# Four recurrent and modulated layers on one core: the order of E's row loads, and the place of the propagated product

**Trace summary.** One profiled execution on the slowest core, in us unless ns is written; L12 is line 12 of the kernel. 1 busy time (PEld: TensorE's weight loads), 2 busy tenths in 40 slices (PEclk: granted clock), 3 DMA queues, 4 the chain that ended last, 5 costly groups with the idle time before them and its releaser, 6 DMA issues.

```text
span 733.3 us, 24966 instructions
## 1 busy us (share of the span) xinstructions
PE 709.4 (97%) x10580; PEld 669.7 (91%) x10580; DVE 502.8 (69%) x1185; ACT 426.1 (58%) x1085; POOL 386.5 (53%) x486
## 2 busy tenths in 40 slices
PE   9999999699899999999999999999999999999995
PEld 8999997244799999999999999999999999999994
DVE  3686642663477777777777777777777777777774
ACT  2336435600366666666666766666666666666663
POOL 1400092001166666666676766767666666666664
PEclk9999999899999999999999999999999999999999
DMA  9964535254301010101010110101010110100010
GB/s 365 392 219 159 158 130 177 97 188 169 118 17 46 24 46 16 46 16 49 22 45 24 38 46 24 46 17 46 17 53 16 46 43 20 46 2 32 2 38 23
DMA packets 44239, 56.40 MB, mean 77 GB/s; under 512 B 2912, under 2 KB 36448, under 8 KB 43104
## 3 DMA queue, kind: packets, MB, share of 16 engines
q1 hardware_dynamic: 43552, 53.75, 20.7%
q10 hardware_dynamic: 576, 1.06, 0.4%
HBM read 29.63 MB, written 25.17 MB: 75 GB/s over the span
## 4 chain that ended last, share of the span: by engine, by line
PE 88%; DMA 4%; DVE 3%; ACT 2%; POOL 1%; issue 1%; SPq 0%; ACTq 0%; POOLq 0%; DVEq 0%
PE bank L688 88%; ACT bank L417 2%; DMA w1T<-in_w 2%; DMA x_rows<-X 1%; DVE h_hi L595 1%; DVE h_lo L622 1%; DVE p_state L595 1%; DMA E<-x_rows 1%; ACT outT L417 0%; POOL x_lo L385 0%; SPq L248 0%; SPq L239 0%; POOL w1sq L321 0%; POOLq L41 0%; POOL X L378 0%
## 5 line engine op out<-in xcount | busy, mean ns | idle before, releaser
L688 PE MATMUL bank<-x_hi,W_hi 128*128 128x128 f16 x1536 | 219.5, 219 | 4.0 <-POOL x_lo L385 2.6
L688 PE MATMUL bank<-x_hi,W_lo 128*128 128x128 f16 x1536 | 219.5, 219 | 0.0
L688 PE MATMUL bank<-h_hi,W_hi 128*128 128x128 f16 x1340 | 185.7, 219 | 0.8
L688 PE MATMUL bank<-h_hi,W_lo 128*128 128x128 f16 x1340 | 185.6, 219 | 0.0
L688 PEld LDWEIGHTS bank<-x_hi,W_hi 128*128 128x128 f16 x1536 | 150.2, 98 | 5.5 <-POOL x_lo L385 3.0
L688 PEld LDWEIGHTS bank<-x_hi,W_lo 128*128 128x128 f16 x1536 | 150.3, 98 | 0.0
L688 PE MATMUL bank<-x_lo,W_hi 128*128 128x128 f16 x1536 | 148.4, 219 | 0.0
L417 ACT ACTIVATE bank<-bank,small,undo_sum 128x128 f32<-128x128 f32 x286 | 106.2, 429 | 69.7 <-PE bank L688 68.8
L688 PEld LDWEIGHTS bank<-h_hi,W_hi 128*128 128x128 f16 x1340 | 130.7, 98 | 3.4 <-DVE h_hi L595 3.4
L688 PE MATMUL bank<-h_lo,W_hi 128*128 128x128 f16 x1340 | 129.6, 219 | 3.5 <-DVE h_lo L622 3.5
L688 PEld LDWEIGHTS bank<-h_hi,W_lo 128*128 128x128 f16 x1340 | 131.1, 98 | 0.0
(11 more groups left out here) (89 smaller groups left out, 1291.0 us busy)
## 6 DMA issues: line engine op xcount, KB each, us to landing
l_rows<-mod SPq DMA_DIRECT2D x32, 256.0 KB, 2.0
L1T<-l_rows SPq DMA_DIRECT2D x64, 128.0 KB, 2.1
x_rows<-X SPq DMA_DIRECT2D x30, 256.0 KB, 3.0
E<-x_rows SPq DMA_DIRECT2D x30, 256.0 KB
out_x<-X SPq DMA_DIRECT2D x15, 512.0 KB, 2.6
X<-in_x SPq DMA_DIRECT2D x3, 2048.0 KB, 26.0
E<-in_w SPq DMA_DIRECT2D x1, 1792.0 KB, 17.3
E<-in_w SPq DMA_DIRECT2D x1, 1536.0 KB, 13.8
```

The costliest lines, as they stand in the source:

```text
L688: return nc.tensor.matmul(dst, lhsT, rhs, start=start, stop=True, skip_group_check=True)
```

**Old kernel.**

| what | value |
|---|---|
| median of three executions | 735.91 us (734.73 to 736.75) |
| the profiled execution's own time | 735.19 us |
| its span | 733.3 us |
| TensorE busy, matmul / weight load | 97% / 91% of the span |
| VectorE, ScalarE, GpSimd busy | 69%, 58%, 53% |
| chain that ended last | TensorE 88%, DMA 4%, VectorE 3%, ScalarE 2% |
| first 16 modulated products, TensorE | 122.34 us, taking 7.03 us |
| the other 112, from the chain | 135.53 us, taking 51.03 us |
| granted clock 122.30 to 129.40, 129.40 to 135.50, 135.50 to 141.00, 141.00 to 150.00 | 1.00, 0.89, 0.50, 1.00 |
| one part of 12 matmuls in a scan step | 0.67 us (218.08 to 218.75) |
| tanh of the propagated state, ScalarE, in one step | starts 219.67 us, takes 0.78 us |

**Task.**

```
x = x + rnn(x, cond)          # h = tanh(h @ Wh + x_t @ Wx + b), 64 steps
x = x + modulated(x, cond)    # E = x.reshape(b, 256, 64) ; (w * cond, normalised) @ E ; reshape back
x = x + gru(x, cond)          # z, r = sigmoid(..), cand = tanh(..), h_new = (1-z) h + z cand
                              # next step starts from tanh(h_new @ Wp + bp) when (t+1) % 4 == 0, t < 63
x = x + latent(x, cond)       # hid, out = sigmoid(..); h = out h + (1-out) tanh(x Wx + hid (h Wh) ..)
```

**Modification.** Each group's load of E is issued right after the group's own store has landed, before the next group's store, instead of one group later. The first step of the last group is stored ahead of the wait for group 14. Of the last group's four row loads, three are issued by ScalarE after the first scan, and one by SyncE. In the last scans the propagated product stands before `reset_input(t + 1)` instead of behind it, and its tanh on ScalarE before the copy to float16 of the third layer's result instead of behind it.

```diff
+        def load_last_rows(engine, j):
+            t = T - GROUP + j
+            at = 64 * (j // 2) + 32 + 16 * (j % 2) + 3
+            engine.wait_ge(last_stored[j], 32)
+            engine.dma_start(E[at:at + 13:4, 1, :], x1_rows[4 * t:4 * t + 4, :]).then_inc(e_second, 16)
...
             for g in range(last):
                 store_x1(GROUP * g, GROUP, x1_stored[g % 4])
-                if g >= 1:
-                    if g == 9:
-                        sp.wait_ge(w_lo_ready, CHUNKS)
-                    wait_stored(g - 1)
-                    load_e(g - 1, e_first if g <= 8 else e_second)
-            store_x1(GROUP * last, 1, last_stored[0])
-            wait_stored(last - 1)
-            load_e(last - 1, e_second)
-            store_x1(GROUP * last + 1, 1, last_stored[1])
-            store_x1(GROUP * last + 2, 1, last_stored[2])
-            load_e_step(0)
-            load_e_step(1)
-            store_x1(GROUP * last + 3, 1, last_stored[3])
-            load_e_step(2)
-            load_e_step(3)
+                if g == last - 1:
+                    store_x1(GROUP * last, 1, last_stored[0])
+                if g == 8:
+                    sp.wait_ge(w_lo_ready, CHUNKS)
+                wait_stored(g)
+                load_e(g, e_first if g < 8 else e_second)
+            for j in range(1, GROUP):
+                store_x1(GROUP * last + j, 1, last_stored[j])
+            load_last_rows(sp, GROUP - 1)
...
# ScalarE, after the first scan
+            for j in range(GROUP - 1):
+                load_last_rows(act, j)
+
             act.wait_ge(scales_ready, 2)
...
# ScalarE, last scans
                 if t < T:
-                    act.wait_ge(x3_ready, t + 1)
-                    nc.scalar.activation(x3_hi[:, t % 2, :], flat(X[:, t, :, :]), ACT.Copy).then_inc(x3_hi_ready, 1)
                     if props(t):
                         act.wait_ge(p_sum, nth_prop(t))
                         gate(pT, P_ps, ACT.Tanh, SP, bp, p_ready)
+                    act.wait_ge(x3_ready, t + 1)
+                    nc.scalar.activation(x3_hi[:, t % 2, :], flat(X[:, t, :, :]), ACT.Copy).then_inc(x3_hi_ready, 1)
...
# TensorE, last scans
-                if t + 1 < T:
-                    reset_input(t + 1)
                 if t < T and props(t):
                     pe.wait_ge(prop_hi, nth_prop(t))
                     part(P_ps, block_at(P0), h2_hi, h2_lo, 0, 8, True)
                     pe.wait_ge(prop_lo, nth_prop(t))
                     part(P_ps, block_at(P0), h2_hi, h2_lo, 8, 12).then_inc(p_sum, 1)
+                if t + 1 < T:
+                    reset_input(t + 1)
                 if t + 1 < T:
                     update_input(t + 1)
                     candidate_input(t + 1)
```

**After the run.** New time over old: 1.0109, so slower.

The changed kernel takes 743.37 us (median of four executions, 742.81 to 745.12) against 735.71 us for the kernel before (four executions). The ratio is 1.0109, 95% interval 1.0097 to 1.0122: about 8 us slower, where 724.3 us was forecast.

The account below looks back on a forecast made before the run. TensorE's waiting was taken to set the end in both changed stages, its queue being full elsewhere. Gains of 3.9 + 1.8 + 6.9 = 12.6 us off 735.9, one held back for collisions, gave 724.3 us, range 721.5 to 728.5.

Parts of the forecast that it names:

- SyncE is free at about 123.4: End of the first scan: with three row loads on ScalarE's queue, SyncE could issue the last store at 123.6, not 127.43.
- The tail of the scan: Start of the modulated products: last store lands 3.6 us after issue, load 3.7; TensorE restarts near 131.6, 3.9 us earlier.
- The clock: 112 products after TensorE's wait for E: granted clock holds instead of falling to 0.50; 49.2 us instead of 51.0, 1.8 gained.
- The moved product: 15 scan steps with propagation: waits for the propagated state shrink, new waits subtracted; net 0.46 us a step, 6.9 in all.
- The way to a slower kernel: Propagated product and later split input stall TensorE all 15 steps, 0.8 us a step beyond savings; about 748 us; slower 0.02.

**Why the prediction was wrong.**

The prediction was 724.3 us, 721.5 to 728.5; the changed kernel takes 743.37 us, 1.1% slower than before, not 1.5% faster.

**The main cause.** The change lets each group's load of E wait for the store just issued, before the next group may be stored. One round of store, landing and load then takes SyncE 7.27 us, and the first scan finishes a group every 7.15 us. The first load of E can be issued only at 37 us, and the next store, now behind it, goes out at 38.44 us, 14 us after its X was complete. At that pace SyncE never makes this up: group 14 is stored at 132.96 us instead of 116.78, and TensorE starts the second half of the modulated products at 152.24 us instead of 135.53. With this order alone undone, and all else of the change kept, the kernel took 726.83 us, 16.5 us less, and TensorE restarted at 134.33 us.

**Why a round is so long.** Of 7.27 us the store's landing takes 5.1, where it took 3.0 before. The store is issued right behind the two loads, in the same queue, and half of its packets pass only when the loads' packets end. With the loads cut to a quarter of their rows, so that three quarters of E were left out, the stores landed in 2.8 us and a round took 4.93 us. With the old order up to group 4, so that only 1.8 us of delay was left, the rounds still took 7.46 us and the time was 732.35 us: the long round does not come from the delay, it only preserves it.

**The step that failed: "SyncE is free at about 123.4".** The prediction read the tail of the scan, 116 to 136 us, in the trace before, and took for granted that SyncE would come to the last store on time, as it did there. In the changed kernel the landing of the last store begins at 143.81 us; the prediction had the store issued at 123.6. SyncE came on time before because the old order issues a store without waiting for the landing of the one just issued. It had group 1's store out at 24.02 us, and it worked off what delay there was, 8 us with group 2, between 39 and 52 us. The diff removes just that: the wait in the loop is now for the store one line above. The timeline of SyncE before, read from 15 us on, shows the first load standing at 37.58 us, when the X of groups 1 and 2 has long been complete, and so what the old order was for.

**The tail of the scan, forecast at 3.9 us.** With three of the last row loads on ScalarE, the last store and the last load were to follow the scan at once, and TensorE to restart at 131.6 us. With the loop's order undone the restart came at 134.33 us, 1.2 us earlier than before and not 3.9. Store and load were taken at the durations that they had before, 3.6 and 3.7 us from their issue. There the last store landed 4.9 us after its issue and the last load after 4.80. The loads that ScalarE issued from 123.74 to 128.40 us were under way at the same time; that these slowed them is not shown.

**The clock, forecast at 1.8 us.** TensorE's wait for E was to shrink from 6.15 to 2.3 us, and the granted clock to hold behind it. In the changed kernel the wait is 22.7 us, and the clock stands at 0.50 from 152.2 to 155.0 us. With the loop's order undone a wait of 4.7 us was left, and the 112 products took 50.79 us, almost the 51.03 of before. They took 48.33 us only where no matmul waited for E, with the loads cut to a quarter and three quarters of E zeros, in one execution: 2.7 us less than before, where 1.8 was forecast. A wait of 2.3 us at this place never came about, so whether the clock would have held there stays open.

**The moved product, forecast at 6.9 us.** Mechanism and sign were right. TensorE's waits for the propagated state, 9.4 us over 15 steps, are gone, and from the 112 products to the end of the span the changed kernel is 8.46 us faster. Alone, the move gives 729.01 us, 6.3 us less than before. The prediction set 2.5 us against the 9.4 for waits that would remain or be new; the profile after has 1.0 us of idle time in all ahead of the weight loads for the state's low half.

**The way to a slower kernel** was sought in the scans, with the propagated product stalling TensorE. It was in the other part of the change.

**What to carry to other kernels.**

A queue that stores and then waits for that store's landing before the next one turns a pipeline into a round trip; compare the round (issue, landing, issue) with the pace of whoever feeds it, and ask what works off a delay once it is there. Do not take a transfer's landing time from the rows of the old order alone; ask what stands ahead of it in the queue in the new one. When a diff reorders a loop, read the loop from its first turn, not only where its last turn meets the critical path.

**What the runs showed of the hardware that was not expected.**

A store can be held up by loads, transfers in the other direction, that stand ahead of it in the same queue. A store of 2 x 256 KB landed in 5.1 us (median) behind two loads of 256 KB and in 2.8 us behind two of 64 KB, with the issue order the same.

A wait of TensorE of 2.3 us was followed by a lower clock in some of the profiled executions and not in others. Near the end, after the last but one step, TensorE waits 2.3 us in all of them. The chain's row of the last 72 products, with the moved product alone:

```profile
715.11 5.83 PE bank L688 x72
```

and the windows view of it around that wait (stretch, length, busy us of PE, PEld, DVE, ACT and POOL with counts, granted clock, DMA share, GB/s):

```profile
710.00:719.00 9.00, 6.67 (x91) 6.50 (x89) 4.36 (x11) 3.46 (x9) 5.82 (x7) 0.81 0.05 17
```

The same two of the changed kernel:

```profile
730.03 4.21 PE bank L685 x72
```

```profile
723.00:732.00 9.00, 6.67 (x121) 6.50 (x118) 6.02 (x15) 4.33 (x12) 4.85 (x6) 1.00 0.05 17
```

The same 72 products took 5.83 us where the clock fell to 0.81 in the stretch, and 4.21 us where it held. The 5.83 us also stood in the changed kernel with the old order of stores and loads, for the whole loop or up to group 4, the 4.21 us also in the kernel before and with the loads cut to a quarter. From the 112 modulated products to the end of the span the moved product alone gained 6.85 us (546.74 less 539.89), the changed kernel 8.46; the difference is these 1.6 us. What decides it was not tried. Each kernel has one profiled execution, and it need not be the kernel that decides: four executions of the changed kernel with the old order for the whole loop had mean granted clocks of 0.992, 0.992, 0.992 and 0.997, and the one at 0.997 was the shortest, 723.91 us against 726.61 to 727.75.
